# A field-pair product on one core: x gathered into a buffer of its own and moved by ScalarE, another share-out of its rows, fewer weight and store pieces

## The chip, the cores and the metric

One core of one Trainium2 chip runs the kernel. The metric is the device time of one execution in microseconds, median of several runs. The profile is of one further execution of the same kernel, and its times are counted from the start of its span.

## The reference, cut to what matters

`r_x` has the shape (2048, 32, 64): 2048 samples, 32 fields, 64 numbers each. `W` holds one 64x64 matrix for each of the 496 pairs of fields i < j. Everything is float32.

```
xi   = x[:, pi, :]                          # pi, pj: the 496 pairs i < j in order
xj   = x[:, pj, :]
proj = einsum('bpd,pod->bpo', xi, W)        # 2048 x 496 x 64
y    = proj * xj
```

The output has 2048 x 496 x 64 float32 numbers, 260 MB. The input x has 16.8 MB, the weights 8.1 MB.

## The kernel before, in words

The batch is cut into 16 tiles of 128 samples, one sample per partition. The host lays the weights out in two halves of the partitions: matrices of even i on partitions 0 to 63, of odd i on 64 to 127; they are loaded once and stay (`w_sb`). For each tile the rows of x lie in one of two buffers `x_sb`, and TensorE transposes them by an identity matrix into one of two buffers `x_t` (16 transposes of 128x128; each holds two fields).

The 496 pairs of a tile are worked through in 21 steps of `plan`: a step has a unit of pairs of an even i (half 0) and one of an odd i (half 1). TensorE multiplies each unit into PSUM (`proj`, two pairs of buffers, used in turn). VectorE multiplies half 0 of every step with x_j out of PSUM into `staged`. Of two steps in three (`pool_steps`) half 1 goes another way: ScalarE copies it from PSUM into `staged`, and GpSimd multiplies it there with x_j. VectorE does the other units of half 1 as well.

`staged` has three parts (slots): steps 0 to 5, 6 to 13 and 14 to 20, of 43,776, 44,032 and 39,168 bytes on each partition. SyncE stores a slot with one DMA when its products are there (L210); a slot is written again when its store has landed (`slot_free`). The first tile is stored in five pieces (`FIRST_MERGED`), the last in four (`LAST_MERGED`).

The order on each engine is written out by hand. SyncE issues the loads of the first two tiles of x, the 13 pieces of the weights (L215 to L222) and the list `rows`, then the stores. TensorE runs tiles 1 to 14 in a hardware loop (`each_tile`); the other engines' programs are unrolled. The transposes of the next tile stand before step 18.

The tiles of x from the third on come in through two queues. GpSimd gathers the 128 rows with an indirect DMA before step 4 (`load_x`, L242); the list of row numbers has an out-of-range number for partitions 12 to 19 (`SKIPPED`), so that nothing is fetched for them. Those eight rows ScalarE loads with a plain DMA before step 3 (`load_skipped`, L284), ahead of the gather, which waits for it. Both need the buffer `x_sb` that the tile before used, and so wait for the last product of that tile.

Of the kernel before, what the change touches and what calls it, by code (L numbers as in the profile page):

```python
# [10 lines left out]
P = 128  # L11
BANK = 512
UNIT = 2 * BANK
TURN_BEFORE = 18
LOAD_BEFORE = 3
GATHER_BEFORE = 4
WARM_UP = 16

MERGED = [[0, 1, 2], [3, 4, 5, 6], [7, 8, 9, 10]]
FIRST_MERGED = [[0], [1, 2], [3, 4], [5, 6], [7, 8, 9, 10]]  # L20
LAST_MERGED = [[0, 1, 2], [3, 4, 5, 6], [7, 8], [9, 10]]

DMA_SCRATCH = 1024


SKIPPED = range(12, 20)
NO_ROW = 1 << 20
# [54 lines left out]
def field_pair_project(nc, x, w, ident, rows, out, fields, dim):  # L82
# [3 lines left out]
    w_at, w_ends = w_columns(fields, dim)  # L86
    assert 2 * dim == P and fields == 32 and tiles % 2 == 0 and tiles >= 4
    assert all(2 * c == fields * dim for c in (UNIT,))


    whole_tile = list(range(TURN_BEFORE)) + ["turn"] + list(range(TURN_BEFORE, len(steps)))
    last_tile = list(range(len(steps)))
    per_tile = len(whole_tile) // 2
    assert len(whole_tile) % 2 == 0

    def items(tile):


        for n, item in enumerate(last_tile if tile.last else whole_tile):
            yield item, (1 + n) % 2, tile.number * per_tile + (1 + n) // 2  # L100

# [16 lines left out]
    def stores_of(merged, k):  # L118

        return sum(slot_of[these[0]] == k for these in merged)  # L120

    slot_range = [(group_range(m[0])[0], sum(group_range(g)[1] for g in m)) for m in MERGED]


    ends = {s: max(w_at[i] + (j - i - 1 + n) * dim for i, j, n in steps[s][0]) for s in range(len(steps))}
    w_cuts = [0, BANK] + [ends[s] for s in range(0, 4)] + [ends[s] for s in (5, 7, 9, 11, 13, 15)] + [
        w_ends[1], w_ends[0]]
    assert w_cuts == sorted(set(w_cuts))
# [18 lines left out]
    with ExitStack() as ctx:  # L147
# [6 lines left out]

        w_sb = sb("w_sb", [P, w_ends[0]])
        x_sb = [sb(f"x_sb{h}", [P, fields * dim]) for h in range(2)]

        x_t = [sb(f"x_t{h}", [P, fields // 2, P]) for h in range(2)]
        ident_sb = sb("ident_sb", [P, P])

        rows_sb = sb("rows_sb", [P, tiles], U32)
        staged = [sb(f"staged{k}", [P, n * dim]) for k, (_, n) in enumerate(slot_range)]
# [8 lines left out]
        x_second_loaded = sem("x_second_loaded")  # L171
        x_loaded = [sem(f"x_loaded{h}") for h in range(2)]
        x_rest_loaded = [sem(f"x_rest_loaded{h}") for h in range(2)]
        w_loaded = [sem(f"w_loaded{c}") for c in range(len(w_cuts) - 1)]
# [19 lines left out]
        def _(sp):  # L194
# [29 lines left out]
            sp.dma_start(x_sb[1][:], x[P:2 * P, :]).then_inc(x_second_loaded, 16)  # L224
            sp.dma_start(rows_sb[:], rows).then_inc(rows_loaded, 16)

# [4 lines left out]
        @block.gpsimd  # L231
        def _(pool):
            def load_x(tile):

                _, b, use = list(items(Tile(tile.number - 1, 1 - tile.parity, None)))[-1]

                pool.wait_ge(emptied[b][1], use + 1)
                pool.wait_ge(pool_scaled[group_of[pool_steps[-1]]], tile.number)
                to = tile.number + 1

                pool.wait_ge(x_rest_loaded[1 - tile.parity], 16 * (to // 2))  # L241
                nc.gpsimd.indirect_dma_start(  # L242
                    x_sb[1 - tile.parity][:], None, x,
                    bass.IndirectOffsetOnAxis(ap=rows_sb[:, to:to + 1], axis=0),
                    bounds_check=batch - 1, oob_is_err=False).then_inc(x_loaded[1 - tile.parity], 16)

            def emit(tile):
                for item, b, use in items(tile):
                    if item == GATHER_BEFORE and not tile.first and not tile.last:
                        if tile.number == 1:  # L250
                            pool.wait_ge(rows_loaded, 16)
                        load_x(tile)
                    if item not in pool_steps:
                        continue
                    for i, j, n in steps[item][1]:
                        product = staged_part(item, i, j, n)

                        pool.wait_ge(emptied[b][1], use + 1)
                        last = nc.gpsimd.tensor_tensor(  # L259
                            product, product, x_sb[tile.parity][:, j * dim:(j + n) * dim], ALU.mult)  # L260
                    g = group_of[item]
                    if item == max(s for s in groups[g] if s in pool_steps):
                        last.then_inc(pool_scaled[g], 1)

            every_tile(emit)

        @block.scalar
        def _(act):
            act.dma_start(ident_sb[:], ident).then_inc(ident_loaded, 16)

            def turned_out(b, use, to):
                for h in range(2):
                    act.wait_ge(filled[b][h], use + 1)
                    nc.scalar.activation(x_t[to][:, h * (UNIT // P):(h + 1) * (UNIT // P), :].rearrange(  # L274
                        "p k b -> p (k b)"), proj[b][h][:], ACT.Copy).then_inc(emptied[b][h], 1)

            def load_skipped(tile):

                _, b, use = list(items(Tile(tile.number - 1, 1 - tile.parity, None)))[-1]

                act.wait_ge(emptied[b][1], use + 1)
                act.wait_ge(pool_scaled[group_of[pool_steps[-1]]], tile.number)
                row = (tile.number + 1) * P
                act.dma_start(x_sb[1 - tile.parity][SKIPPED.start:SKIPPED.stop, :],  # L284
                              x[row + SKIPPED.start:row + SKIPPED.stop, :]
                              ).then_inc(x_rest_loaded[1 - tile.parity], 16)

            def emit(tile):
                for item, b, use in items(tile):
                    if item == LOAD_BEFORE and not tile.first and not tile.last:  # L290
                        load_skipped(tile)
                    if item == "turn":
                        turned_out(b, use, 1 - tile.parity)
                    elif item in pool_steps:
                        (i, j, n), = steps[item][1]
                        k = slot_of[group_of[item]]
                        if item == min(s for s in pool_steps if slot_of[group_of[s]] == k):
                            slot_free(act, tile, k)
                        act.wait_ge(filled[b][1], use + 1)
                        nc.scalar.activation(staged_part(item, i, j, n), proj[b][1][:, 0:n * dim],  # L300
                                             ACT.Copy).then_inc(emptied[b][1], 1)

            turned_out(0, 0, 0)
            every_tile(emit)

        @block.tensor
        def _(pe):
            def turn(b, of, h):

                for n in range(UNIT // P):  # L310
                    k = h * (UNIT // P) + n
                    last = nc.tensor.transpose(proj[b][h][:, n * P:(n + 1) * P],  # L312
                                               x_sb[of][:, k * P:(k + 1) * P], ident_sb[:])
                last.then_inc(filled[b][h], 1)
# [10 lines left out]
            def project(tile, s, b, use):  # L325
# [3 lines left out]
                for h in range(2):  # L329
# [3 lines left out]
                    for i, col, at, width in pieces(steps[s][h]):  # L333
                        last = nc.tensor.matmul(  # L334
                            proj[b][h][:, at:at + width], x_t[tile.parity][half, i // 2, :],
                            w_sb[half, col:col + width], start=True, stop=True)
                    last.then_inc(filled[b][h], 1)

            def emit(tile):
                for item, b, use in items(tile):  # L340
                    if item == "turn":

                        if tile.first:
                            pe.wait_ge(x_second_loaded, 16)
                        else:
                            loads = tile.half + 1 if tile.parity else tile.half
                            pe.wait_ge(x_loaded[1 - tile.parity], 16 * loads)
                            pe.wait_ge(x_rest_loaded[1 - tile.parity], 16 * loads)
                        for h in range(2):
                            pe.wait_ge(emptied[b][h], use)  # L350
                            turn(b, 1 - tile.parity, h)
                    else:
                        project(tile, item, b, use)
# [4 lines left out]
            for h in range(2):  # L358
                pe.wait_ge(x_first_loaded[h], 16)
                turn(0, 0, h)  # L360
            for h in range(2):
# [5 lines left out]
        def _(dve):  # L367
            def emit(tile):
# [3 lines left out]
                for item, b, use in items(tile):  # L372
                    if item == "turn":
                        continue
# [51 lines left out]
```

## Time and profile before

| What | Value |
|---|---|
| median of 3 runs | 675.5 us (673.65 to 676.71) |
| the profiled execution's own time | 674.19 us |
| its span | 672.4 us |
| TensorE busy | 578.1 us (86%) |
| VectorE busy | 412.5 us (61%) |
| GpSimd busy | 404.4 us (60%) |
| ScalarE busy | 206.4 us (31%) |
| moved by DMA | 285.20 MB, 424 GB/s on average |

The span runs from the first to the last instruction. "DMA share" in a view is the mean busy share of the core's 16 DMA engines; a packet that began in a stretch counts for it, so short stretches can show over 1.0. The clock that TensorE was granted is a column of the stretches.

### The profile page before, as it was taken

To read this page: it belongs to the slowest core of one execution; us is meant where nothing else is said; L and a number is where in the kernel's file an instruction comes from. 1 tells how busy PE (TensorE), PEld (TensorE's weight loads), DVE (VectorE), ACT (ScalarE), POOL (GpSimd) and SP (SyncE) were. 2 spreads that over 40 slices of the span, in tenths; PEclk is the share of its full clock that TensorE was granted. 3 is DMA by queue.
4 is the path that set the end of the run, shared out by engine and by line. 5 is a ranking of instruction groups with operands and counts; after the bars stand their busy time and mean duration, and the time that the engine had idled before them with its cause. 6 is when DMAs were issued, how large, how long until landed. Compare 5 with 4: busy or idle time off the path is not lost.

```text
span 672.4 us, 6957 instructions
## 1 busy us (share of the span) xinstructions
PE 578.1 (86%) x2704; PEld 346.3 (51%) x2704; DVE 412.5 (61%) x528; ACT 206.4 (31%) x257; POOL 404.4 (60%) x242
## 2 busy tenths in 40 slices
PE   5999897989898897889989889898989989889840
PEld 4565554646465464545636455464645546455420
DVE  1777485666666676566756656675666756656640
ACT  3333332333332232333323232242332323232210
POOL 1859467574766667476565756756566575756530
PEclk9999898998899899988979899898999989999775
DMA  8999999999999999999999999999999999999996
GB/s 339 394 430 438 442 414 448 428 426 434 433 426 439 422 448 418 443 420 437 426 421 436 424 442 429 434 426 425 431 436 424 428 418 436 435 427 431 438 427 293
DMA packets 12128, 285.20 MB, mean 424 GB/s; under 512 B 1680, under 2 KB 1808, under 8 KB 3536
## 3 DMA queue, kind: packets, MB, share of 16 engines
q1 hardware_dynamic: 9728, 270.28, 94.0%
q0 software_dynamic: 2016, 13.76, 4.9%
q10 hardware_dynamic: 368, 0.98, 0.4%
q8 instruction: 5, 0.08, 0.0%
q14 instruction: 11, 0.09, 0.0%
HBM read 25.89 MB, written 260.05 MB: 425 GB/s over the span
## 4 chain that ended last, share of the span: by engine, by line
DMA 56%; PE 27%; DVE 7%; POOL 5%; ACT 1%; issue 1%; SPq 0%; DVEq 0%; POOLq 0%
DMA out_dram<-staged 51%; PE proj L334 25%; DVE staged L384 7%; POOL staged L259 5%; DMA x_sb<-x_dram,rows_sb 3%; ACT staged L300 1%; DMA x_sb<-x_dram 1%; PE proj L312 1%; DMA ident_sb<-ident_dram 1%; PE proj L357 1%; ACT x_t L274 0%; POOL x_sb L242 0%; SPq L208 0%; DVEq L147 0%; POOLq L241 0%
## 5 line engine op out<-in xcount | busy, mean ns | idle before, releaser
L334 PE MATMUL proj<-w_sb,x_t 64*128 64x512 f32 (+7 forms) x2432 | 543.6, 551 | 54.6 <-DVE staged L384 53.2
L384 DVE TENSOR_TENSOR staged<-proj,x_sb 128x1024 f32<-128x1024 f32 (+7 forms) x528 | 412.5, 827 | 235.2 <-PE proj L334 161.9
L259 POOL TENSOR_TENSOR staged<-staged,x_sb 128x1024 f32<-128x1024 f32 (+4 forms) x224 | 389.7, 1754 | 201.3 <-ACT staged L300 198.6
L334 PEld LDWEIGHTS proj<-w_sb,x_t 64*128 64x128 f32 x2432 | 314.3, 194 | 280.5 <-issue 134.1
L300 ACT ACTIVATE staged<-proj 128x1024 f32<-128x1024 f32 (+4 forms) x224 | 174.0, 788 | 398.9 <-PE proj L334 304.6
L274 ACT ACTIVATE x_t<-proj 128x1024 f32<-128x1024 f32 x32 | 31.1, 1021 | 37.6 <-PE proj L312 37.6
L312 PE MATMUL proj<-ident_sb,x_sb 128*128 128x128 f32 x256 | 32.5, 282 | 7.4 <-DMA x_sb<-x_dram,rows_sb 7.3
L242 POOL DMA_INDIRECT x_sb<-x_dram,rows_sb x14 | 14.6, 1040 | 39.4 <-DVE staged L384 21.6
L312 PEld LDWEIGHTS proj<-ident_sb,x_sb 128*128 128x128 f32 x256 | 28.7, 144 | 13.0 <-DMA x_sb<-x_dram,rows_sb 11.4
L357 PE MATMUL proj<-ident_sb 128*128 128x128 f32 x16 | 3.6, 418 | 5.5 <-DMA ident_sb<-ident_dram 5.5
L357 PEld LDWEIGHTS proj<-ident_sb 128*128 128x128 f32 x16 | 3.3, 224 | 5.5 <-DMA ident_sb<-ident_dram 5.5
L274 ACT ACT_TABLE_LOAD x1 | 1.3, 1283 | 1.2 <-PEq L418 1.2
L418 POOL MEMSET const-float32-0.0<- 128x1 f32 x1 | 0.1, 100 | 0.2 <-issue 0.2
L418 POOL MEMSET const-uint8-127<- 128x1 uint8 x1 | 0.1, 120 | 0.0
L418 POOL MEMSET const-bfloat16-1.0<- 128x1 bf16 x1 | 0.1, 114 | 0.0
L418 POOL MEMSET const-float32-1.0<- 128x1 f32 x1 | 0.1, 106 | 0.0
## 6 DMA issues: line engine op xcount, KB each, us to landing
out_dram<-staged SPq DMA_DIRECT2D x15, 5504.0 KB
out_dram<-staged SPq DMA_DIRECT2D x15, 5472.0 KB, 26.0
out_dram<-staged SPq DMA_DIRECT2D x15, 4896.0 KB, 26.7
out_dram<-staged SPq DMA_DIRECT2D x1, 3520.0 KB, 18.8
out_dram<-staged SPq DMA_DIRECT2D x1, 3008.0 KB
out_dram<-staged SPq DMA_DIRECT2D x1, 2784.0 KB, 22.6
out_dram<-staged SPq DMA_DIRECT2D x1, 2496.0 KB
out_dram<-staged SPq DMA_DIRECT2D x1, 2112.0 KB, 24.2
```

The costliest lines, as they stand in the source:

```text
L242: nc.gpsimd.indirect_dma_start(x_sb[1 - tile.parity][:], None, x, bass.IndirectOffsetOnAxis(ap=rows_sb[:, to:to + 1], axis=0), bounds_chec ...
L259: last = nc.gpsimd.tensor_tensor(product, product, x_sb[tile.parity][:, j * dim:(j + n) * dim], ALU.mult)
L274: nc.scalar.activation(x_t[to][:, h * (UNIT // P):(h + 1) * (UNIT // P), :].rearrange("p k b -> p (k b)"), proj[b][h][:], ACT.Copy).then_i ...
L300: nc.scalar.activation(staged_part(item, i, j, n), proj[b][1][:, 0:n * dim], ACT.Copy).then_inc(emptied[b][1], 1)
L312: last = nc.tensor.transpose(proj[b][h][:, n * P:(n + 1) * P], x_sb[of][:, k * P:(k + 1) * P], ident_sb[:])
L334: last = nc.tensor.matmul(proj[b][h][:, at:at + width], x_t[tile.parity][half, i // 2, :], w_sb[half, col:col + width], start=True, stop=True)
L357: nc.tensor.transpose(proj[1][0][:, 0:P], ident_sb[:], ident_sb[:])
L384: last = nc.vector.tensor_tensor(staged_part(item, i, j, n), proj[b][h][:, at:at + n * dim], x_sb[tile.parity][:, j * dim:(j + n) * dim], ...
L418: nc = bacc.Bacc("TRN2", target_bir_lowering=False, num_devices=1, dynamic_dma_scratch_size=DMA_SCRATCH)
```

## The change

A third buffer `x_in` takes the gathered rows, and ScalarE copies it into the free `x_sb` with one instruction before step 3 (`move_x`). GpSimd gathers two tiles ahead: all rows but those of partitions 16 to 19 before step 13 (`load_x`), and those four rows before step 6 with an indirect DMA of four partitions (`load_apart`), through a second set of columns in `rows`. ScalarE's plain DMA is gone. `x_t` is now one buffer: fields 0 to 15 of the next tile are transposed before step 16 (`turn_low`), fields 16 to 31 of the tile itself before step 8 (`turn_high`), four transposes into each of two PSUM buffers. The list `rows` is loaded from ScalarE's queue. The weights come in pieces with nine bounds in place of fourteen, the first tile has four stores in place of five, the last three in place of four. TensorE's loop stands as it was, over a changed body.

```diff
-TURN_BEFORE = 18
-LOAD_BEFORE = 3
-GATHER_BEFORE = 4
+TURN_LOW_BEFORE = 16
+TURN_HIGH_BEFORE = 8
+MOVE_BEFORE = 3
+APART_BEFORE = 6
+GATHER_BEFORE = 13
+LOW_PAIR = {"turn_low": 0, "turn_high": 8}
...
-FIRST_MERGED = [[0], [1, 2], [3, 4], [5, 6], [7, 8, 9, 10]]
-LAST_MERGED = [[0, 1, 2], [3, 4, 5, 6], [7, 8], [9, 10]]
+FIRST_MERGED = [[0], [1, 2], [3, 4, 5, 6], [7, 8, 9, 10]]
+LAST_MERGED = MERGED
...
-SKIPPED = range(12, 20)
+APART = range(16, 20)
...
-    w_cuts = [0, BANK] + [ends[s] for s in range(0, 4)] + [ends[s] for s in (5, 7, 9, 11, 13, 15)] + [
-        w_ends[1], w_ends[0]]
+    w_cuts = [0, BANK] + [ends[s] for s in (0, 1, 3, 7, 11)] + [w_ends[1], w_ends[0]]
...
+            def load_apart(number):
+                if number > 2:
+                    pool.wait_ge(x_moved, number - 2)
+                at = tiles + number
+                nc.gpsimd.indirect_dma_start(
+                    x_in[APART.start:APART.stop, :], None, x,
+                    bass.IndirectOffsetOnAxis(ap=rows_sb[0:len(APART), at:at + 1], axis=0),
+                    bounds_check=batch - 1, oob_is_err=False).then_inc(x_apart_loaded, 16)
+            def load_x(number):
+                pool.wait_ge(x_apart_loaded, 16 * (number - 1))
+                nc.gpsimd.indirect_dma_start(
+                    x_in[:], None, x, bass.IndirectOffsetOnAxis(ap=rows_sb[:, number:number + 1], axis=0),
+                    bounds_check=batch - 1, oob_is_err=False).then_inc(x_loaded, 16)
...
+            def move_x(tile):
+                _, b, use = list(items(Tile(tile.number - 1, 1 - tile.parity, (tile.number - 1) // 2)))[-1]
+                act.wait_ge(emptied[b][1], use + 1)
+                act.wait_ge(pool_scaled[group_of[pool_steps[-1]]], tile.number)
+                act.wait_ge(x_loaded, 16 * tile.number)
+                nc.scalar.activation(x_sb[1 - tile.parity][:], x_in[:], ACT.Copy).then_inc(x_moved, 1)
...
-    rows[SKIPPED.start:SKIPPED.stop] = NO_ROW
+    rows[APART.start:APART.stop, :numbers.shape[1]] = NO_ROW
+    rows[:len(APART), numbers.shape[1]:] = numbers[APART.start:APART.stop]
```

## Rows read from the trace of the kernel before

**Rows 1.** The page: slices of DMA, its packets, the queues.
```profile
DMA  8999999999999999999999999999999999999996
DMA packets 12128, 285.20 MB, mean 424 GB/s; under 512 B 1680, under 2 KB 1808, under 8 KB 3536
q0 software_dynamic: 2016, 13.76, 4.9%
q10 hardware_dynamic: 368, 0.98, 0.4%
```
**Rows 2.** Three of thirteen stretches of one tile each, with their mean. Columns: busy us (instructions) per engine, granted clock, DMA share, GB/s.
```profile
110.20:150.70 40.50, 35.75 (x168) 21.62 (x168) 25.71 (x33) 12.78 (x16) 25.31 (x15) 0.96 1.01 434
312.20:352.60 40.40, 36.91 (x170) 21.84 (x168) 25.86 (x33) 12.53 (x17) 25.38 (x15) 0.92 0.99 425
554.60:595.00 40.40, 35.60 (x173) 20.62 (x170) 25.80 (x33) 12.78 (x16) 26.54 (x16) 1.00 1.00 430
sum 525.20, PE 468.58 PEld 277.55 DVE 334.74 ACT 165.88 POOL 327.60; mean PE 36.04 PEld 21.35 DVE 25.75 ACT 12.76 POOL 25.20
```
**Rows 3.** Stretches of the end, same columns.
```profile
652.00:664.00 12.00, 0.00 (x0) 0.00 (x0) 0.00 (x0) 0.00 (x0) 0.00 (x0) 0.50 0.96 414
647.70:672.40 24.70, 0.00 (x0) 0.00 (x0) 0.00 (x0) 0.00 (x0) 0.00 (x0) 0.50 0.78 335
664.00:666.00 2.00, 0.00 (x0) 0.00 (x0) 0.00 (x0) 0.00 (x0) 0.00 (x0) 0.50 0.62 267
666.00:669.00 3.00, 0.00 (x0) 0.00 (x0) 0.00 (x0) 0.00 (x0) 0.00 (x0) 0.50 0.49 208
669.00:670.00 1.00, 0.00 (x0) 0.00 (x0) 0.00 (x0) 0.00 (x0) 0.00 (x0) 0.50 0.24 101
671.00:672.00 1.00, 0.00 (x0) 0.00 (x0) 0.00 (x0) 0.00 (x0) 0.00 (x0) 0.50 0.00 0
```
**Rows 4.** DMA issues: tensors, queue, count, KB each, median us from issue to landing.
```profile
out_dram<-staged SPq DMA_DIRECT2D x1, 3520.0 KB, 18.8
w_sb<-w_dram SPq DMA_DIRECT2D x1, 1536.0 KB, 18.9
x_sb<-x_dram ACTq DMA_DIRECT2D x14, 64.0 KB
x_sb<-x_dram,rows_sb POOLq DMA_INDIRECT x14, 20.6
```
**Rows 5.** The chain that ended last, around 230 us: start, us, what.
```profile
230.65 1.55 POOL staged L259
232.26 26.13 DMA out_dram<-staged
```
**Rows 6.** SyncE's DMA issues in order of time: start, us from first to last, line, count.
```profile
2.12 5.57 SPq L218 DMA_DIRECT2D w_sb<-w_dram  x11
25.55 6.78 SPq L210 DMA_DIRECT2D out_dram<-staged  x2
32.00 5.45 SPq L210 DMA_DIRECT2D out_dram<-staged  x2
```
**Rows 7.** GpSimd and ScalarE in order of time: start, us, line, operation, shape, count, idle before.
```profile
35.50 1.54 POOL L259 TENSOR_TENSOR staged<-staged,x_sb 128x640 f32<-128x640 f32 x1 [1.11 <-ACT staged L300]
224.69 4.70 POOL L259 TENSOR_TENSOR staged<-staged,x_sb 128x896 f32<-128x896 f32 x3 [1.83 <-ACT staged L300]
255.94 1.03 POOL L242 DMA_INDIRECT x_sb<-x_dram,rows_sb  x1 [3.29 <-DMA x_sb<-x_dram]
246.94 0.92 ACT L300 ACTIVATE staged<-proj 128x896 f32<-128x896 f32 x1 [0.77 <-PE proj L334]
249.95 0.81 ACT L300 ACTIVATE staged<-proj 128x768 f32<-128x768 f32 x1 [2.09 <-PE proj L334]
```
**Rows 8.** Groups of instructions by line and shape: busy us, mean ns of one, idle before.
```profile
L274 ACT ACTIVATE x_t<-proj 128x1024 f32<-128x1024 f32 x32 | 31.1, 1021 | 37.6 <-PE proj L312 37.6
L300 ACT ACTIVATE staged<-proj 128x512 f32<-128x512 f32 x80 | 47.7, 596 | 66.5 <-PE proj L334 54.2 <-DMA out_dram<-staged 12.3
```

More of the change, by code:

```diff
@@ L87, in field_pair_project @@
     assert 2 * dim == P and fields == 32 and tiles % 2 == 0 and tiles >= 4
+    assert all(i >= fields // 2 for s in range(TURN_LOW_BEFORE, len(steps)) for unit in steps[s] for i, _, _ in unit)
     assert all(2 * c == fields * dim for c in (UNIT,))
[L91 to L94, printed above, removed]
     def items(tile):
-        for n, item in enumerate(last_tile if tile.last else whole_tile):
-            yield item, (1 + n) % 2, tile.number * per_tile + (1 + n) // 2
+        here = list(range(len(steps)))
+        if not tile.last:
+            here.insert(TURN_LOW_BEFORE, "turn_low")
+        if not tile.first:
+            here.insert(TURN_HIGH_BEFORE, "turn_high")
+        per_tile = len(steps) + 2
+        for n, item in enumerate(here):
+            uses = n + 1 if tile.first else tile.parity * per_tile + n
+            yield item, uses % 2, tile.half * per_tile + uses // 2
     pool_steps = [s for s in range(len(steps) - 1) if s % 3 != 2]
@@ L120, in stores_of @@
         return sum(slot_of[these[0]] == k for these in merged)
-    slot_range = [(group_range(m[0])[0], sum(group_range(g)[1] for g in m)) for m in MERGED]
     ends = {s: max(w_at[i] + (j - i - 1 + n) * dim for i, j, n in steps[s][0]) for s in range(len(steps))}
-    w_cuts = [0, BANK] + [ends[s] for s in range(0, 4)] + [ends[s] for s in (5, 7, 9, 11, 13, 15)] + [
-        w_ends[1], w_ends[0]]
+    w_cuts = [0, BANK] + [ends[s] for s in (0, 1, 3, 7, 11)] + [w_ends[1], w_ends[0]]
     assert w_cuts == sorted(set(w_cuts))
@@ L155, in field_pair_project @@
         w_sb = sb("w_sb", [P, w_ends[0]])
+        x_in = sb("x_in", [P, fields * dim])
         x_sb = [sb(f"x_sb{h}", [P, fields * dim]) for h in range(2)]
-        x_t = [sb(f"x_t{h}", [P, fields // 2, P]) for h in range(2)]
+        x_t = sb("x_t", [P, fields // 2, P])
         ident_sb = sb("ident_sb", [P, P])
-        rows_sb = sb("rows_sb", [P, tiles], U32)
+        rows_sb = sb("rows_sb", [P, 2 * tiles], U32)
         staged = [sb(f"staged{k}", [P, n * dim]) for k, (_, n) in enumerate(slot_range)]
@@ L171, in field_pair_project @@
         x_second_loaded = sem("x_second_loaded")
-        x_loaded = [sem(f"x_loaded{h}") for h in range(2)]
-        x_rest_loaded = [sem(f"x_rest_loaded{h}") for h in range(2)]
+        x_loaded = sem("x_loaded")
+        x_apart_loaded = sem("x_apart_loaded")
+        x_moved = sem("x_moved")
         w_loaded = [sem(f"w_loaded{c}") for c in range(len(w_cuts) - 1)]
@@ L224, in _ @@
             sp.dma_start(x_sb[1][:], x[P:2 * P, :]).then_inc(x_second_loaded, 16)
-            sp.dma_start(rows_sb[:], rows).then_inc(rows_loaded, 16)
             every_tile(emit)
@@ L232, in _ @@
         def _(pool):
[L233 to L241, printed above, removed]
-                nc.gpsimd.indirect_dma_start(
-                    x_sb[1 - tile.parity][:], None, x,
-                    bass.IndirectOffsetOnAxis(ap=rows_sb[:, to:to + 1], axis=0),
-                    bounds_check=batch - 1, oob_is_err=False).then_inc(x_loaded[1 - tile.parity], 16)
+            def load_apart(number):
+                if number > 2:
+                    pool.wait_ge(x_moved, number - 2)
+                at = tiles + number
+                nc.gpsimd.indirect_dma_start(
+                    x_in[APART.start:APART.stop, :], None, x,
[6 more added lines that the diff above has]
+                    bounds_check=batch - 1, oob_is_err=False).then_inc(x_loaded, 16)
             def emit(tile):
                 for item, b, use in items(tile):
-                    if item == GATHER_BEFORE and not tile.first and not tile.last:
-                        if tile.number == 1:
+                    if item == APART_BEFORE and tile.number + 2 < tiles:
+                        if tile.first:
                             pool.wait_ge(rows_loaded, 16)
-                        load_x(tile)
+                        load_apart(tile.number + 2)
+                    if item == GATHER_BEFORE and tile.number + 2 < tiles:
+                        load_x(tile.number + 2)
                     if item not in pool_steps:
@@ L269, in _, with turned_out @@
             act.dma_start(ident_sb[:], ident).then_inc(ident_loaded, 16)
-            def turned_out(b, use, to):
+            act.dma_start(rows_sb[:], rows).then_inc(rows_loaded, 16)
+            def move_x(tile):
[4 more added lines that the diff above has]
+                nc.scalar.activation(x_sb[1 - tile.parity][:], x_in[:], ACT.Copy).then_inc(x_moved, 1)
+            def turned_out(b, use, low, count):
                 for h in range(2):
                     act.wait_ge(filled[b][h], use + 1)
[L274 to L286, printed above, removed]
+                    at = low + h * (count // 2)
+                    nc.scalar.activation(x_t[:, at:at + count // 2, :].rearrange("p k b -> p (k b)"),
+                                         proj[b][h][:, 0:count // 2 * P], ACT.Copy).then_inc(emptied[b][h], 1)
             def emit(tile):
                 for item, b, use in items(tile):
[L290 to L293, printed above, removed]
+                    if item == MOVE_BEFORE and not tile.first and not tile.last:
+                        move_x(tile)
+                    if item in LOW_PAIR:
+                        turned_out(b, use, LOW_PAIR[item], fields // 4)
                     elif item in pool_steps:
@@ L301, in emit @@
                                              ACT.Copy).then_inc(emptied[b][1], 1)
-            turned_out(0, 0, 0)
+            turned_out(0, 0, 0, fields // 2)
             every_tile(emit)
@@ L307, in _, with turn @@
         def _(pe):
-            def turn(b, of, h):
-                for n in range(UNIT // P):
-                    k = h * (UNIT // P) + n
+            def turn(b, of, h, low, count):
+                for n in range(count // 2):
+                    k = low + h * (count // 2) + n
                     last = nc.tensor.transpose(proj[b][h][:, n * P:(n + 1) * P],
@@ L334, in project @@
                         last = nc.tensor.matmul(
-                            proj[b][h][:, at:at + width], x_t[tile.parity][half, i // 2, :],
+                            proj[b][h][:, at:at + width], x_t[half, i // 2, :],
                             w_sb[half, col:col + width], start=True, stop=True)
@@ L340, in emit @@
                 for item, b, use in items(tile):
-                    if item == "turn":
-                        if tile.first:
+                    if item in LOW_PAIR:
+                        of = 1 - tile.parity if item == "turn_low" else tile.parity
+                        if item == "turn_low" and tile.first:
                             pe.wait_ge(x_second_loaded, 16)
[L345 to L348, printed above, removed]
+                        elif item == "turn_low":
+                            pe.wait_ge(x_moved, tile.number)
                         for h in range(2):
                             pe.wait_ge(emptied[b][h], use)
-                            turn(b, 1 - tile.parity, h)
+                            turn(b, of, h, LOW_PAIR[item], fields // 4)
                     else:
@@ L359, in _ @@
                 pe.wait_ge(x_first_loaded[h], 16)
-                turn(0, 0, h)
+                turn(0, 0, h, 0, fields // 2)
             for h in range(2):
@@ L372, in emit @@
                 for item, b, use in items(tile):
-                    if item == "turn":
+                    if item in LOW_PAIR:
                         continue
@@ L408 @@
         w[h * dim:(h + 1) * dim, :halves[h].shape[1]] = halves[h]
-    rows = np.arange(batch, dtype=np.uint32).reshape(-1, P).T.copy()
-    rows[SKIPPED.start:SKIPPED.stop] = NO_ROW
+    numbers = np.arange(batch, dtype=np.uint32).reshape(-1, P).T
+    rows = np.full((P, 2 * numbers.shape[1]), NO_ROW, np.uint32)
+    rows[:, :numbers.shape[1]] = numbers
+    rows[APART.start:APART.stop, :numbers.shape[1]] = NO_ROW
+    rows[:len(APART), numbers.shape[1]:] = numbers[APART.start:APART.stop]
     arrays = {
```

## The prediction

> **What bounds the kernel now.** First the page's slices: the DMA digit is 9 in every slice but the first and the last [rows 1]. Second, one stretch per tile: the DMA share is 0.99 to 1.01 in all thirteen stretches from 110 to 635 us (three stand in the rows) at 425 to 435 GB/s, while TensorE works 36.0 us of 40.4 and the others 12.8 to 25.8 [rows 2]. So the transfers bound the kernel: no engine of the sixteen has an idle moment there. Third, how much room computation has: a store takes 26.1 us from issue to landing [rows 5]; its 5.50 MB at 430 GB/s are 13.1 us of moving, so it stands some 13 us behind the store before it. Products that come up to 13 us later cost nothing.
>
> Then the time is that of the DMA engine with the most work, and the end shows how unequal they are. Share times 16 is the number of engines at work: 0.96 (all, within the error of counting packets by their start) from 652 to 664 us, about 10 of them from 664 to 666, 8 from 666 to 669, 4 from 669 to 670; no packet starts after 671, and a last packet of 16,896 B takes 0.63 us, so the last engine is done by 671.6 [rows 3]. The profiled execution's own 674.19 us is that end plus 2.6.
>
> The loads explain the groups. A row of 8,192 B takes 0.305 us of one engine (430 GB/s / 16 = 26.9 GB/s). All 16 share stores and weights equally. The gather moved 13.76 MB = 14 x 120 rows, and the queue of ScalarE's load had 368 packets: 144 of the identity (128 and 16 completions), and 16 for each of 14 loads, which is 8 rows and 8 completions, so 8 engines with a row each [rows 1]. Those 8 engines therefore carry 14 x 0.305 = 4.3 us more than the others, and these are the 8 that still work from 666 on.
>
> The Trainium skill, "DMA: Bandwidth & Descriptors", section "The descriptor swizzle", puts partitions 12 to 15 on engine 3 and 16 to 19 on engine 4, beside 44 to 51; no view here names engines.
>
> Whatever the map, an engine has 8 of the 128 partitions, so twelve to nineteen belong to two engines at least if blocks of four or eight go together, and each of the two has 4 gathered rows per tile and one of ScalarE's: 5, against 8 on the early half. Were they as fast as others, they would be done 14 x 3 x 0.305 = 12.8 us before the early half, at about 652, and the share from 652 to 664 would be 14/16 = 0.88. It is 0.96 [rows 3], and no stretch before shows them idle [rows 2]. So both spared engines lose about 13 us or more elsewhere: they are slow, and the rows left out pay for it. On this the forecast turns.
>
> **The change part by part.**
>
> *Rows of x, engine by engine.* The bytes stay the same. Per tile the engine of partitions 12 to 15 goes from 5 rows to 8 of the large gather, plus its part of four rows apart. How those four fall is not in the trace: nothing on this engine (0 rows) or one each time (14 rows) are the bounds; evenly over 16 engines it is 3.5 in 14 tiles, which I take. Added: 14 x 3 + 3.5 = 45.5 rows x 0.305 = 13.9 us (12.8 to 17.1). The engine of 16 to 19 loses ScalarE's row and gains 3.5: 3.2 us less. The other six of the late group likewise lose 14 and gain 3.5: 3.2 us less. The early group gains 1.1.
>
> *Where the engine of 12 to 15 ends.* It is one of the eight with a row from ScalarE, so it ended between 666 and 671.6; I take the middle, 668.8. With 13.9 us more: 682.7; with 2.6 us to the execution's own time: 685.3. Bounds: 666 + 12.8 + 2.6 = 681 and 671.6 + 17.1 + 2.6 = 691. Its per-tile extra is 1 us, so all slots wait for it and the others idle a little; since every store waits for its own packets too, its queue stays as full as the queues are now.
>
> *The second gather.* 14 more gather issues of 1.03 us on GpSimd [rows 7], which works 25.2 us of 40.4 [rows 2]; nothing, under the 13 us. Its wait for `x_moved` is met by the move before step 3, three steps earlier. The large gather now waits for the small one; queued behind it on GpSimd are the products of step 13 on. Seven steps lie between, and a landing can be bounded by the large gather's 20.6 us [rows 4] from above and by nothing from below; by the 13 us it is covered up to 13 us of stand. GpSimd's present 3.29 us of waiting for ScalarE's load before the gather [rows 7] goes; late next there is the ScalarE copy of step 4.
>
> *The move.* 128x2048 from `x_in` is not in the trace; two 128x1024 copies are 2.04 us [rows 8], below nothing is excluded since it adds an instruction, above twice that. I take 2.0. It waits for the gather two tiles ahead: the product of step 12 ends at 224.69 + 4.70 = 229.4, plus 20.6 is 250.0; ScalarE is free for it at 247.9 (step 1's copy ends), and its copy of step 3 began at 249.95 [rows 7]. So ScalarE stands 2.1 us, step 3's copy slips to 252.0, and behind it step 4's and GpSimd's products; that is 2 us of 13. Nothing.
>
> *The turns.* 16 transposes as before; four copies of 128x512 at 596 ns for two of 1021 [rows 8]: 0.3 us a tile on ScalarE, two more exchanges of PSUM buffers for TensorE; nothing, under the same cover.
>
> *Weights.* The last big piece, issued by 7.7 us, lands 18.9 us later, at 26.6 [rows 4, 6]; the piece that now ends latest serves step 12 on, and step 13's product on GpSimd (640 wide) stood at 35.50 [rows 7]. Earlier pieces land a piece later at most; if TensorE did wait, the first store could slip by a few us before the loads' queue is dry. Nothing. Fewer pieces save no bytes.
>
> *Stores.* The first tile's third store waits for the issue that ended at 37.45; the store before it, issued at 25.55, lands at 44.35 [rows 4, 6]: 6.9 us to spare. In the last tile the piece of steps 14 on waits to 647.7. From there 335 GB/s x 24.7 us = 8.27 MB remain [rows 3], 5.01 of them in that store, so 3.26 MB or 7.6 us are ahead of it: nothing. *The list* costs SyncE nothing, which then waits for its first store, and lands before step 6.
>
> Sum: 674.2 + (682.7 - 671.6) = 685.3; I say 685. The profiled execution lies 1.3 us under the median of the runs shown; on that scale it would be 686.
>
> **Rivals.**
>
> *Balance, on the other side.* The loss of the engine of 12 to 15 may come from its left-out rows, or from one queue's load meeting another's, and go with them. Then it ends with the rest, and ScalarE's rows, which made eight engines late, are gone: 671.6 - 3.2 + 2.6 = 671.0, or 669.9 if the rows apart fall on other engines. It decides if that engine's loss falls under about 3 us of 13. For it: a slow engine is seen here only through rows left out. Against it: two are seen, and only one stays spared.
>
> The Trainium skill, same page, section "Latency and other measured facts", says that engines 7 and 15 are usually slower. By that rule those of partitions 12 to 19 are not, and this rival holds; the trace does not agree, since the two spared ones did not finish early.
>
> *No change.* The loss is small but the four rows apart always go to the same late engines: they keep 9 rows, 674.
>
> *Half.* The loss falls by half: 685.3 - 6.5 = 679.
>
> *A ring through the move.* Gather, landing, move, steps 3 to 12, next gather: the move would end at 252.0, a tile before at 211.6, and 17.8 us lie from there to 229.4; 20.6 + 2.0 + 17.8 = 40.4 [rows 2, 4, 7]. Without the waits for stores in the 17.8 it is less, and that is all its slack. If gathers land later, ScalarE stands longer in each tile, and the delay adds up until the 13 us are used: 1.2 us a tile over the forecast's 41.4 gives 14 x 1.2 - 13 = 4 us, 689.
>
> **How the numbers follow.** Forecast 685, own range 681 to 691: 0.62. Ring, 689: 0.06. Half: 0.08, on both sides of 678. Balance: 0.12, mostly over the bound. No change: 0.12. About 0.5% is what a measurement of this kernel can tell from no change. So slower 0.73, same 0.17, faster 0.10. Range 672 to 690, which leaves out most of balance and the upper tip.
>
> **What would show it.** Right: the end of the changed trace has a long tail in which one engine works (share near 0.06) for 8 us or more; tile stretches of about 41 us with a share under 1.0; queue q10 without x rows; more packets in q0. Wrong: a tail as short as now and tiles of 40.2 us (balance); or a share that falls while stores are issued late (ring).

## The result and the profile after

The changed kernel takes 672.34 us (median; 670.46 to 673.81) against 675.41 us (673.65 to 676.75): a ratio of 0.9948, with a 95% interval of 0.9934 to 0.9962. It is faster by half a per cent, where 685 was forecast; the time is near the 671.0 of the rival called balance. The profiled execution takes 672.28 us and its span is 670.5 us, 1.9 us less than before.

The page of the changed kernel, its DMA packets and three of its queues (packets, MB, share of sixteen engines):

```profile
DMA packets 11344, 285.21 MB, mean 425 GB/s; under 512 B 1792, under 2 KB 1920, under 8 KB 2752
q0 software_dynamic: 2464, 14.68, 5.2%
q10 hardware_dynamic: 288, 0.08, 0.1%
q14 instruction: 11, 0.09, 0.0%
```

From the third tile on, all of x now comes through q0 and none through q10 [rows 1]. The 2464 packets are 14 x 144 of the large gather and 14 x 32 of the small one: four of 8,192 B, a row each, and 28 of 4 B.

Its stretches of one tile, and then of the end (busy time by engine, granted clock, DMA share, GB/s):

```profile
110.20:150.60 40.40, 36.15 (x163) 21.10 (x161) 23.36 (x31) 13.99 (x18) 24.06 (x16) 0.92 1.01 434
312.20:352.60 40.40, 36.47 (x177) 21.21 (x175) 27.00 (x37) 15.34 (x20) 27.98 (x18) 1.00 1.02 439
554.60:595.00 40.40, 37.38 (x172) 21.50 (x170) 25.84 (x34) 15.01 (x20) 25.10 (x15) 0.96 1.00 429
652.00:664.00 12.00, 0.00 (x0) 0.00 (x0) 0.00 (x0) 0.00 (x0) 0.00 (x0) 0.50 0.98 422
664.00:666.00 2.00, 0.00 (x0) 0.00 (x0) 0.00 (x0) 0.00 (x0) 0.00 (x0) 0.50 0.37 157
666.00:668.00 2.00, 0.00 (x0) 0.00 (x0) 0.00 (x0) 0.00 (x0) 0.00 (x0) 0.50 0.09 39
668.00:670.00 2.00, 0.00 (x0) 0.00 (x0) 0.00 (x0) 0.00 (x0) 0.00 (x0) 0.50 0.05 20
```

The tiles are as full as before and no longer [rows 2]. The end differs: where ten engines worked from 664 to 666 us and eight after that [rows 3], now six work on average (0.37 x 16), then one or two, then one. There is no tail of 8 us.

Its groups of what was added (busy us, mean ns, idle before and its releaser):

```profile
L299 ACT ACTIVATE x_sb<-x_in 128x2048 f32<-128x2048 f32 x14 | 26.7, 1910 | 60.8 <-DMA x_in<-x_dram,rows_sb 60.8
L306 ACT ACTIVATE x_t<-proj 128x512 f32<-128x512 f32 (+1 forms) x62 | 35.1, 610 | 16.1 <-PE proj L333 16.1
L261 POOL DMA_INDIRECT x_in<-x_dram,rows_sb x14 | 14.5, 1035 | 2.1 <-issue 1.2
L252 POOL DMA_INDIRECT x_in<-x_dram,rows_sb x14 | 13.5, 964 | 2.6 <-issue 2.6
```

The move is 1.91 us (2.0 were taken) and ScalarE stands 60.8 / 14 = 4.3 us a tile for the gather (2.1 were taken); GpSimd doesn't stand for the small gather. The tiles are no longer for it.

When each of the sixteen DMA engines ends can be had from the trace's list of packets: every engine closes a store with a packet of 4 bytes, so the sixteen of the last store are the sixteen ends. (Before, they aren't the last sixteen in time: three late engines closed the store ahead of it only at 666.4 to 666.6 us.) In us, latest first (the kernels e4 to e12 are told of below):

```
before   671.6 671.5 671.4 670.1 669.8 669.6 669.3 667.9 | eight from 665.8 to 664.1
after    669.6 667.5 666.1 665.8 | twelve from 665.6 to 664.0
e4       680.3 672.8 | fourteen from 672.1 to 671.9
e9       681.8 674.3 673.3 | thirteen from 672.6 to 672.3
e5       668.2 667.8 667.3 667.2 | eleven from 666.7 to 665.3 | 662.8
e8       667.5 666.6 666.4 666.3 | twelve from 665.9 to 664.2
e10      667.2 667.0 667.0 667.0 | eleven from 666.8 to 665.0 | 662.2
e12      669.4 669.1 669.0 668.7 667.8 667.3 667.1 | nine from 664.3 to 662.8
```

Before, eight engines ended late, as the prediction has it; after, one alone is late, 2.1 us behind the next. The time went from 671.6 to 669.6 with the latest end.

A second thing was worked out from the same list: within one engine a packet begins within some 4 ns of the end of the one before it, and so packets can be joined into sixteen chains (each packet's duration less the usual one of its size is then what that engine lost). By it one engine of the kernel before has store packets 2 to 4% too long all the time, about 1.1 us a tile and 17 us in all; another one loses 16 us too, but nearly all in the packets that run beside a gather, and only from the third gather on. These are the two with 4 gathered rows. In the changed kernel only the first kind is left. The chains are an inference, since packets of several engines often begin within a few ns of each other; the kernels below test it.

### The profile page after: what moved, and what is told of

It is laid out like the page before. It is cut to its first block, busy times and chain, and to the rows that moved or that the text cites. A ratio compares the mean times of both kernels' runs of the same rounds, so it can differ in the third digit from the quotient of the medians.

```text
span 670.5 us, 6991 instructions
## 1 busy us (share of the span) xinstructions
PE 581.5 (87%) x2704; PEld 340.1 (51%) x2704; DVE 410.4 (61%) x528; ACT 231.6 (35%) x301; POOL 418.5 (62%) x256
## 2 busy tenths in 40 slices
DMA packets 11344, 285.21 MB, mean 425 GB/s; under 512 B 1792, under 2 KB 1920, under 8 KB 2752
## 3 DMA queue, kind: packets, MB, share of 16 engines
q0 software_dynamic: 2464, 14.68, 5.2%
## 4 chain that ended last, share of the span: by engine, by line
DMA 55%; PE 25%; DVE 10%; POOL 3%; ACT 2%; issue 1%; DVEq 0%; ACTq 0%; POOLq 0%
DMA out_dram<-staged 42%; PE proj L355 21%; DMA x_in<-x_dram,rows_sb 13%; DVE staged L404 10%; PE proj L333 3%; POOL staged L279 3%; ACT x_sb L299 1%; ACT staged L321 1%; DMA ident_sb<-ident_dram 1%; PE proj L377 1%; POOL x_in L252 0%; ACT x_t L306 0%; DVEq L401 0%; ACTq L298 0%; DVEq L158 0%
## 5 line engine op out<-in xcount | busy, mean ns | idle before, releaser
L355 PEld LDWEIGHTS proj<-w_sb,x_t 64*128 64x128 f32 x2432 | 305.3, 191 | 256.9 <-issue 135.5
L321 ACT ACTIVATE staged<-proj 128x1024 f32<-128x1024 f32 (+4 forms) x224 | 171.2, 785 | 331.1 <-PE proj L355 252.4
L333 PE MATMUL proj<-ident_sb,x_sb 128*128 128x128 f32 x256 | 39.4, 304 | 21.3 <-DVE staged L404 21.3
L333 PEld LDWEIGHTS proj<-ident_sb,x_sb 128*128 128x128 f32 x256 | 31.5, 155 | 40.1 <-DVE staged L404 33.1
L299 ACT ACTIVATE x_sb<-x_in 128x2048 f32<-128x2048 f32 x14 | 26.7, 1910 | 60.8 <-DMA x_in<-x_dram,rows_sb 60.8
L306 ACT ACTIVATE x_t<-proj 128x512 f32<-128x512 f32 (+1 forms) x62 | 35.1, 610 | 16.1 <-PE proj L333 16.1
L261 POOL DMA_INDIRECT x_in<-x_dram,rows_sb x14 | 14.5, 1035 | 2.1 <-issue 1.2
L252 POOL DMA_INDIRECT x_in<-x_dram,rows_sb x14 | 13.5, 964 | 2.6 <-issue 2.6
```

What stands on the lines that cost most here:

```text
L252: nc.gpsimd.indirect_dma_start(x_in[APART.start:APART.stop, :], None, x, bass.IndirectOffsetOnAxis(ap=rows_sb[0:len(APART), at:at + 1], ax ...
L261: nc.gpsimd.indirect_dma_start(x_in[:], None, x, bass.IndirectOffsetOnAxis(ap=rows_sb[:, number:number + 1], axis=0), bounds_check=batch - ...
L299: nc.scalar.activation(x_sb[1 - tile.parity][:], x_in[:], ACT.Copy).then_inc(x_moved, 1)
L306: nc.scalar.activation(x_t[:, at:at + count // 2, :].rearrange("p k b -> p (k b)"), proj[b][h][:, 0:count // 2 * P], ACT.Copy).then_inc(em ...
L355: last = nc.tensor.matmul(proj[b][h][:, at:at + width], x_t[half, i // 2, :], w_sb[half, col:col + width], start=True, stop=True)
```

## The experiments

Theory A says that the engine of partitions 12 to 15 is an ordinary one, and that the loss seen on it is waiting: an engine with less work comes a few us ahead of the slowest, and then its packets take longer on the record. Theory B is the prediction's: it loses some 13 us whatever rows it is given, because it is slow, as that of 16 to 19 is, or, as put before e1, because of the place or the target of the gather. Ratios are to the kernel before, on the same chip, with a 95% interval.

**e1: the kernel before, with partitions 12 to 15 gathered like all others.**

```diff
-SKIPPED = range(12, 20)
+SKIPPED = range(16, 20)
```

> The kernel before with rows left out of the gather for partitions 16 to 19 alone (ScalarE loads those four). Theory A, the engine of partitions 12 to 15 lost time only because its own rows were left out: it carries 8 or 9 rows like the late engines of before and ends with them, 674 us, no change. Theory B, it loses about 13 us a run to the place of this gather or to its target x_sb, whatever rows are left out: it gets 3 to 4 rows more per tile, 14 x 3 x 0.305 = 12.8 to 17.1 us, and the time is 684 to 688 us, with one engine alone at work at the end.

678.03 us, 1.0025 (1.0000 to 1.0050). The profiled execution is the fastest of the ten, 675.38; the slowest took 680.34. Its end stretches:

```profile
668.00:670.00 2.00, 0.00 (x0) 0.00 (x0) 0.00 (x0) 0.00 (x0) 0.00 (x0) 0.50 0.38 161
670.00:672.00 2.00, 0.00 (x0) 0.00 (x0) 0.00 (x0) 0.00 (x0) 0.00 (x0) 0.50 0.14 59
672.00:674.00 2.00, 0.00 (x0) 0.00 (x0) 0.00 (x0) 0.00 (x0) 0.00 (x0) 0.50 0.02 8
```

That engine got 14 x 3 or 4 rows more, 13 to 17 us, and the last packet starts in 672 to 674 us where none started after 671 [rows 3]. B would have one engine at work until 681 or later, and a time of 684 or more, which none of the ten reached. B falls here. A's 674 was missed as well, by 4 us: the engine ended somewhat later, and where these 4 us come from was not followed up.

**e4 and e9: the changed kernel with nothing apart, and with partitions 20 to 23 apart in place of 16 to 19.** e4 drops `load_apart` and gathers all 128 rows at once; e9 is one line:

```diff
-APART = range(16, 20)
+APART = range(20, 24)
```

> The changed kernel with no rows apart: one gather of all 128 rows before step 13. If the engine of partitions 16 to 19 is slow whatever is gathered, its four rows left out pay for it; with 14 x 4 rows of 0.305 us back and 3.5 rows apart less it ends 16 us later: 682 to 686 us, one engine alone at work at the end. If no engine is slow by itself: 671 to 673 us.

> The changed kernel with the rows of partitions 20 to 23 apart instead of 16 to 19. Theory: one engine, that of partitions 16 to 19, is slow by itself, and only its own rows left out help. Then this is the kernel with nothing apart over again: 682 to 686, a tail of some 8 us in which one engine works (share near 0.06). Rival: it does not matter which engine is spared (a second gather of four rows helps by being there, or any engine with 8 rows ends late): 672 to 675 and no tail.

e4: 683.09 us, 1.0097 (1.0065 to 1.0129). e9: 684.45 us, 1.0127 (1.0099 to 1.0155). Three stretches of one tile of e4, and its end:

```profile
273.40:314.20 40.80, 38.32 (x180) 22.17 (x176) 26.56 (x35) 14.59 (x20) 27.49 (x17) 0.96 1.01 437
559.00:599.80 40.80, 36.60 (x170) 20.80 (x168) 25.51 (x34) 14.45 (x20) 25.41 (x15) 0.96 1.00 423
599.80:640.60 40.80, 37.90 (x180) 22.02 (x180) 26.77 (x35) 14.06 (x20) 26.18 (x15) 0.96 0.97 417
...
672.00:674.00 2.00, 0.00 (x0) 0.00 (x0) 0.00 (x0) 0.00 (x0) 0.00 (x0) 0.50 0.05 20
676.00:680.00 4.00, 0.00 (x0) 0.00 (x0) 0.00 (x0) 0.00 (x0) 0.00 (x0) 0.50 0.05 20
```

And the end of e9:

```profile
676.00:680.00 4.00, 0.00 (x0) 0.00 (x0) 0.00 (x0) 0.00 (x0) 0.00 (x0) 0.50 0.07 29
680.00:682.00 2.00, 0.00 (x0) 0.00 (x0) 0.00 (x0) 0.00 (x0) 0.00 (x0) 0.50 0.05 20
```

A share of 0.05 is one engine of sixteen at work, for 7.5 us behind the others. It needs its own rows left out: four others don't help (e9). So the engine of 16 to 19 is slow by itself, and the prediction was right on this one. The tiles of e4 show more. Late in the run fifteen engines are ahead and wait; the bytes fall from 437 to 423 GB/s, and the share still reads 1.00 (0.97 in the last of the three, at 417). The packets themselves are longer: one of 8,192 B of a gather usually takes 309 ns, and 142 of 1792 take 1.4 times that or more in e4, 144 in e9 and 6 in the changed kernel. So a packet that waits counts as busy. This is the reading that misled the prediction: a share of 1.00 doesn't exclude that an engine has little to do. Where fifteen wait, as in e4, the GB/s show it; where one does, as in e5 below, they hardly can: from 40 to 640 us both e5 and the changed kernel move 432 GB/s.

**e5: the changed kernel with partitions 12 to 19 apart**, so that the ordinary engine is spared again (`APART = range(12, 20)`).

> The changed kernel with eight rows apart (partitions 12 to 19) in place of four. The engine of 12 to 15 is then spared as in the kernel before, in the new place of the gather. Theory A, an engine that is spared rows of a gather loses in the gather what it saved, wherever the gather stands: it ends with the others, share 0.96 or more from 652 to 664 us. Theory B, it lost that only in the place the gather had before: it is done by about 652 us, and the share from 652 to 664 is 15/16, 0.94, or less. The time is 672 to 674 us in both, since the other engines set it and get one row more in every four tiles.

671.07 us, 0.9933 (0.9911 to 0.9956). Its end:

```profile
652.00:664.00 12.00, 0.00 (x0) 0.00 (x0) 0.00 (x0) 0.00 (x0) 0.00 (x0) 0.50 0.98 425
664.00:666.00 2.00, 0.00 (x0) 0.00 (x0) 0.00 (x0) 0.00 (x0) 0.00 (x0) 0.50 0.73 313
666.00:668.00 2.00, 0.00 (x0) 0.00 (x0) 0.00 (x0) 0.00 (x0) 0.00 (x0) 0.50 0.09 39
```

An ordinary engine (by e1) has 14 x 4 rows or 17 us less to carry than most, and the share from 652 to 664 us is 0.98 where one idle engine would leave 0.94; the earliest end is 662.8, only 2.5 to 5.4 us before the others. That is what the kernel before showed. By the chains this engine lost 12.3 us in longer store packets, 11.2 of them in packets that are over 5% too long. Its five instruction packets (see e8) account for under 2 of these, so the rest is most likely waiting. The one late engine of the changed kernel is gone as well, and the time is 1 us under the 672 to 674 that both theories gave.

**e6 and e12: the changed kernel with the share-out of before.** ScalarE loads partitions 12 to 19 with a plain DMA into `x_in`; in e12 it does so before step 9 in place of step 6.

```diff
-APART = range(16, 20)
+APART = range(12, 20)
...
+                act.dma_start(x_in[APART.start:APART.stop, :],
+                              x[number * P + APART.start:number * P + APART.stop, :]).then_inc(x_apart_loaded, 16)
```

> The changed kernel with the share-out of before: rows of partitions 12 to 19 left out of the gather and loaded by ScalarE with a plain DMA into x_in before step 6. Theory A1, the gain of the change is its share-out (no eight engines with a row more in each tile): six engines have 9 rows a tile again instead of 8.25, 10.5 x 0.305 = 3.2 us, so 675 to 676 us, as before. Theory A2, the gain is from the new buffer, the move or the place: 672 to 673 us.

> The kernel of e6 (the change with ScalarE's plain load of partitions 12 to 19 into x_in, the share-out of before) with that load three steps later, before step 9. In e6 and e11 a small load of x went out at 22 to 23 us of the first tile and the stretch 26 to 30 us moved only 239 and 226 GB/s, against 346 to 377 where it went out after 26 us: 1.3 us lost once. Theory: the early small load made that hole, and the share-out of before costs the new structure nothing else: the stretch is back over 340 GB/s and the time is 671.0 to 671.6, under that of the change (672.3). Rival: the hole comes from something else or doesn't set the end, and eight engines with 9 rows cost what they did: 672.4 to 673.

e6: 672.56 us, 0.9960 (0.9948 to 0.9973). e12: 672.13 us, 0.9932 (0.9919 to 0.9946). A stretch of the first tile and one of the end, of e6 and then of e12:

```profile
26.00:30.00 4.00, 4.00 (x19) 2.33 (x16) 3.07 (x5) 1.77 (x3) 3.27 (x3) 1.00 0.98 239
666.00:668.00 2.00, 0.00 (x0) 0.00 (x0) 0.00 (x0) 0.00 (x0) 0.00 (x0) 0.50 0.36 157
```

```profile
26.00:30.00 4.00, 3.95 (x18) 2.45 (x18) 3.07 (x5) 1.77 (x4) 3.86 (x3) 1.00 0.99 382
666.00:668.00 2.00, 0.00 (x0) 0.00 (x0) 0.00 (x0) 0.00 (x0) 0.00 (x0) 0.50 0.36 157
```

The six engines with 9 rows are late again (0.36 x 16), as the table of ends has them, and yet the time is that of the changed kernel within 0.3 us; the ratios lie 0.12 and 0.16% from its 0.9948, on either side. So the new share-out gives nothing that can be seen here: it frees eight engines, and another one ends just as late. What was won came with the other parts: the nine-row engines end at 667.1 to 669.4 in e12 and at 669.6 to 671.6 before. By the chains, each of them lost 2 to 3 us in long packets before and under 2 in e12. What made those packets long (the shorter time from gather to use, the wait of one gather for the other load) was not told apart, and the single `x_t` and the turns were not tried alone. e12's theory was half right: the stretch is back at 382 GB/s, but the time missed its 671.0 to 671.6, and the rival's 672.4 to 673 too. The kernel before took 677.2 on the chip of e12, against 675.3 to 675.8 on the others, so times from different chips decide nothing this small.

**e7 and e8: which program is looped.** In e7 TensorE's program is unrolled; in e8 VectorE's is put in a loop:

```diff
-            every_tile(emit)
+            each_tile(dve, emit)
```

> The changed kernel with TensorE's tiles 1 to 14 written out instead of in a loop. Theory L, the engine of partitions 16 to 19 is slow because TensorE's loop reads its instructions again and again through it: its loss of about 1.1 us a tile goes, it is done about 15 us early (share about 0.94 from 652 to 664 us), and there are many more packets in the instruction queues, which other engines carry; the time is 671 us or, where these fall on one engine, up to 685. Rival, it is slow for another reason: no change of its loss, share 0.97 or more there, and only the added instruction packets count.

> The changed kernel with VectorE's tiles 1 to 14 in a hardware loop too. Fewer instruction packets (16 now) should leave the latest engine earlier: 669 to 671 us, if the instructions that are fetched set the end. Theory L, a second loop slows the engine of partitions 16 to 19 by about as much again: up to 1 us a tile, 676 to 684 us, with that engine alone at work at the end.

e7: 672.06 us, 0.9953 (0.9934 to 0.9973). e8: 670.48 us, 0.9932 (0.9911 to 0.9953). A queue and the end of e7, then of e8:

```profile
q8 instruction: 21, 0.34, 0.2%
666.00:668.00 2.00, 0.00 (x0) 0.00 (x0) 0.00 (x0) 0.00 (x0) 0.00 (x0) 0.50 0.36 157
```

```profile
q14 instruction: 7, 0.06, 0.0%
666.00:668.00 2.00, 0.00 (x0) 0.00 (x0) 0.00 (x0) 0.00 (x0) 0.00 (x0) 0.50 0.05 20
```

The loop of TensorE is not what slows the engine of 16 to 19; by the chains it still loses 17.2 us. But with the four instruction packets fewer of e8 the latest end is at 667.5 in place of 669.6. (Of the times alone this is less sure: the change's ten run from 670.46 to 673.81, e8's six from 668.71 to 672.10, and the ratios' intervals overlap.) By the chains the latest engine of the changed kernel has five of the eleven packets of q14, of 8 KB and 0.31 us each, and some 0.35 us of longer packets behind each one: 3.3 us. The latest engine of e8 has one. e5, which takes the rows of 12 to 15 off, cures the same lateness, and by its chains the spared engine that ends at 662.8 has five such packets, within 4 us of the same times; so the late engine is most likely the one of 12 to 15.

**e10: both**, partitions 12 to 19 apart and VectorE in a loop.

> The changed kernel with partitions 12 to 19 apart and VectorE's program in a hardware loop: both steps that helped alone. Theory: the latest engine is that of partitions 12 to 15, late by its instruction packets; the loop takes most of them, the spared rows the rest, and both cannot be had twice: 669.0 to 670.5, now with all engines within 2 us. Rival: they are separate costs on separate engines and add up: 667.5 to 668.5.

670.16 us, 0.9921 (0.9899 to 0.9943): the lowest median of all, but not told apart from e8's 670.48. Its end:

```profile
664.00:666.00 2.00, 0.00 (x0) 0.00 (x0) 0.00 (x0) 0.00 (x0) 0.00 (x0) 0.50 0.73 313
666.00:668.00 2.00, 0.00 (x0) 0.00 (x0) 0.00 (x0) 0.00 (x0) 0.00 (x0) 0.50 0.00 0
```

The two don't add up, which fits that they cure one engine. Now no packet starts after 666 us, and fifteen engines end within 2.3 us.

**e2: the kernel before, with its eight rows gathered by GpSimd**, just ahead of the large gather, in place of ScalarE's load; no `x_in`. The edit puts a second indirect DMA, of partitions 12 to 19, in front of the one in `load_x`.

> The kernel before with its eight left-out rows gathered by GpSimd with an indirect DMA of eight partitions right before the large gather, in place of ScalarE's plain DMA; all else as before. Theory A1, the gain of the change is that no eight engines carry a row more each time: if the eight rows go round over all 16 engines, the late eight lose 14 rows and gain 7, 2.1 us less, 672 to 673 us. Theory A2, the gain is from the gather's new place and buffer: 675 us, no change.

692.17 us, 1.0231 (1.0186 to 1.0277), which no theory expected. What GpSimd waits for before the large gather, what TensorE waits for in rows of x (us in total, times, longest), and a tile:

```profile
POOL x_sb L247 <- DMA x_sb<-x_dram,rows_sb: 96.0, 11, 9.8
POOL x_sb L247 <- issue: 26.1, 3, 9.0
PE proj L304 <- DMA x_sb<-x_dram,rows_sb: 36.7, 7, 7.3
```

```profile
110.00:150.00 40.00, 34.26 (x162) 21.98 (x159) 23.31 (x31) 12.31 (x15) 19.35 (x13) 0.91 0.98 422
```

GpSimd stands 8.7 us in each tile for the first gather to land, TensorE waits 36.7 us in all for rows of x, and the 13 us of cover are used up: 422 GB/s where it was 434 [rows 2]. A second gather is not free here. In the changed kernel it is: there GpSimd doesn't stand for it, since `x_in` lets it go out seven steps ahead.

**e11: the changed kernel with its gathers at the old places** (`APART_BEFORE = 4`, `GATHER_BEFORE = 5`).

> The changed kernel with its two gathers at the places that loads had before: the small one before step 4, the large one before step 5, in place of steps 6 and 13. Theory: the place does not matter as long as the buffer is free and GpSimd finds the small gather landed; but the large one comes one step behind the small one, so GpSimd stands for a landing of about 15 us in each tile, which is about the cover of 13 us: 673 to 682. Rival: the gain of the change came from the new place alone, away from the stores: then 675, the time of before, with no stand on GpSimd.

674.11 us, 0.9971 (0.9955 to 0.9987). GpSimd's waits, then the start:

```profile
POOL x_in L261 <- DMA x_in<-x_dram,rows_sb: 70.8, 12, 6.4
```

```profile
0.00:60.00 60.00, 53.00 (x254) 33.29 (x254) 34.04 (x41) 20.74 (x24) 36.08 (x25) 1.00 0.98 386
40.00:640.00 600.00, 545.65 (x2529) 310.29 (x2526) 386.15 (x498) 219.58 (x284) 396.72 (x240) 0.96 1.00 432
```

And the same stretches of the changed kernel, then 26 to 30 us of it and of e11:

```profile
40.00:640.00 600.00, 545.67 (x2534) 316.64 (x2533) 388.22 (x499) 218.08 (x284) 394.09 (x238) 0.97 1.00 432
0.00:60.00 60.00, 50.87 (x243) 32.25 (x245) 33.30 (x40) 20.62 (x24) 32.23 (x23) 1.00 0.98 398
26.00:30.00 4.00, 4.00 (x18) 2.31 (x16) 3.06 (x5) 1.77 (x3) 3.77 (x4) 1.00 1.00 374
26.00:30.00 4.00, 3.96 (x17) 2.25 (x17) 3.06 (x5) 1.77 (x4) 0.00 (x0) 1.00 1.03 226
```

GpSimd stands 6 us a tile, and from 40 us on this costs nothing: 432 GB/s in both, the cover holds. The loss is at the start: 12 GB/s less for 60 us are 0.7 MB, or 1.7 us at 430 GB/s, and 1.8 us lie between the medians. Most of it is one stretch, 26 to 30 us, where 374 - 226 = 148 GB/s less are 0.6 MB. GpSimd stands in it (0.00 busy) for the small gather; but e6 has nearly the same hole with GpSimd at work, so the stand is not its only possible cause.

**e3: the kernel before with only the weight and store pieces of the change.**

> The kernel before with the changed pieces of weights and stores alone (eight weight pieces, four stores in the first tile, three in the last). The prediction: nothing, within 1 us of before, since each store has 7 us to spare. Rival: fewer pieces give the 3 us of the change, 672 us.

675.43 us, 0.9983 (0.9961 to 1.0005): nothing, as predicted.

## Why the prediction was wrong, step by step

- *What bounds the kernel: right.* The transfers do, and the time is the latest engine's end plus a little (669.6 and 672.28 us).
- *Eight engines late by ScalarE's rows: right*, by the ends before and by e12. That they would be freed was right too.
- *The step that failed: "So both spared engines lose about 13 us or more elsewhere: they are slow, and the rows left out pay for it."* It was drawn from a share of 0.96 where two idle engines would leave 0.88, and from stretches without an idle engine. e4 and e9 show that one of the two is slow, e1 that the other is not, and e5 that a spared ordinary engine reads as busy all the same. So the 13.9 us of rows given back to the engine of 12 to 15 did not put it at 682.7 but took the place of its waiting; it ended 13.1 us or more earlier, at 669.6 at the latest.
- *The rival* that came true was named with its point: "It decides if that engine's loss falls under about 3 us of 13." It fell to nearly that: 4.05 us of long packets by the chain of the latest engine, to which five instruction packets add 1.5. The rival's reason, a loss that goes with the left-out rows, is what e1 and e5 show; it did not foresee the instruction packets. Its time of 671.0 was 1.3 us under the profiled 672.28, and that one engine accounts for all of it: the others end by 667.5. Its chance of 0.12 was too low for a question on which both readings fitted every row.
- *The rule of the Trainium skill* ("DMA: Bandwidth & Descriptors", section "Latency and other measured facts": engines 7 and 15 are usually the slow ones) was set aside because two spared engines did not finish early. For the engine of 12 to 15, which the rule doesn't name, the runs agree with it. For that of 16 to 19 they don't: this is neither 7 nor 15 by the section "The descriptor swizzle" of the same page of the Trainium skill, and by the chains it lost 16 to 18 us in the kernel before, the changed one, e7 and e12.
- *The rows apart* were taken to rotate, 3.5 in 14 tiles on each engine: the chains show 3 or 4 on most. *The second gather, the move, the turns, weights and stores* at nothing: right as far as the time shows, with e3 for the weights and stores, the group of the move and e11 beside it, though ScalarE stands twice as long as worked out; the turns were not tried alone.

## What to carry to other kernels

A DMA share near 1.0 does not say that every engine has work: an engine that is ahead waits inside its packets, and these count as busy. Before an engine is called slow, look at the GB/s beside the share (they tell where many engines wait), at each engine's last completion, and at which packets are long: those of one engine always, or only some of them. Where an engine's left-out work is the only evidence on it, one run that gives it back decides, and until then both readings deserve a like chance.

## What the runs showed of the hardware

- One DMA engine, that of partitions 16 to 19, is slower by itself: its store packets take 2 to 4% longer, 1.1 us in a tile of 40.4 by the chains, and with its rows given back it ends 7.5 us behind the others (e4, e9). It is so on four chips (e4 and e9 by their ends, e7 and e12 by their chains). Its cause stays open; TensorE's loop is not it (e7).
- Fetching a program costs the DMA engines time. VectorE's in a loop took four packets of 8 KB out; the median of e8 is 1.9 us under the change's, by the ratios to before 1.1 us. The Trainium skill, "Runtime: NRT & Kernel Launch", section "Instruction fetch mechanics", calls the cost of such a refill mostly hidden; on VectorE, which runs the program, no wait for it stands out here (0.6 us in all are put down to nothing else), but the DMA engine that carries it ended 2.1 us behind the next.
- A small load of x sent at 22 us of the first tile went with 239 and 226 GB/s from 26 to 30 us (e6, e11), and at 25.9 us with 382 (e12) and at 26.3 us with 374 (the change), the share being about 1.0 each time; why was not tried.
